# Moving the rounding of the context blocks from GpSimd to ScalarE, and cutting GpSimd's subtraction into four pieces

### What does this kernel compute?

```python
kh = _split_heads(k @ w_k.T + b_k)        # k = v = ctx_1024, 25088 x 512; 16 heads of 32
vh = _split_heads(v @ w_v.T + b_v)
scores = jnp.einsum('bhqd,bhkd->bhqk', qh, kh) / jnp.sqrt(jnp.float32(d_k))
attn = jax.nn.softmax(scores, axis=-1)
out = jnp.einsum('bhqk,bhkd->bhqd', attn, vh)
...
return out @ w_o.T + b_o
```

### What does the change do?

ScalarE now rounds the blocks from the third on, 512 columns at a time: one `Copy` after the exponential of slots 3, 7, 11 and 15 and the high part of the keys that follows it. GpSimd subtracts 512 columns after each of these. The first two blocks stay with GpSimd, in pieces of 512 columns. The semaphore `split_done` becomes two, one for high and one for low pieces; who waited for the split block now waits for its four low pieces.

```diff
-                sp.wait_ge(split_done, 2 * r.count(b) + 2)
+                sp.wait_ge(ctx_lo_done, CT * (r.count(b) + 1))
...
             def split_blocks(r):
+
                 def split_block(b, first, last, load):
                     if load:
-                        pool.wait_ge(k_made, G * (r.count(b) + 1))
-                        pool.wait_ge(v_made, KT * (r.count(b) + 1))
-                        split(r, after(b, 2))
+                        for c in range(CT):
+                            pool.wait_ge(ctx_hi_done, CT * (r.count(b) + 2) + c + 1)
+                            pool.tensor_tensor(c_sb[:, b[1], 1, c], staging[:, b[1], c],
+                                               c_sb[:, b[1], 0, c].bitcast(F32), ALU.subtract).then_inc(ctx_lo_done, 1)
...
                         if g == 0:
-                            pe.wait_ge(split_done, 2 * r.count(nxt) + 2)
+                            pe.wait_ge(ctx_lo_done, CT * (r.count(nxt) + 1))
...
             def attend(r):
+                def context_hi(b, c, first):
+
+                    if c == 0:
+                        act.wait_ge(ctx_loaded[b[1]], 16 * (after(b, 2)[0] + r.past_loads[b[1]] + 1))
+                        act.wait_ge(k_made, G * (r.count(b) + 1))
+                        act.wait_ge(v_made, KT * (r.count(b) + 1))
+                        if first:
+                            act.wait_ge(ctx_lo_done, CT * (r.past + 2))
+                    act.activation(c_sb[:, b[1], 0, c], staging[:, b[1], c], ACT.Copy).then_inc(ctx_hi_done, 1)
+
                 def exp_block(b, first, last, load):
                     for s in range(SLOTS):
                         exps(r, b, s, first)
                         if s % KT == KT - 1 and not last:
                             key_hi(r, after(b), s // KT, False, 7)
+                        if s % KT == KT - 1 and load:
+                            context_hi(b, s // KT, first)
                 over_blocks(act, exp_block)
```

More of the change, by code:

```diff
@@ L247, in perceiver_layer @@
         ctx_loaded = [sem("ctx_loaded0"), sem("ctx_loaded1")]
-        split_done, acc_zeroed, ones_row_set = sem("split_done"), sem("acc_zeroed"), sem("ones_row_set")
+        ctx_hi_done, ctx_lo_done = sem("ctx_hi_done"), sem("ctx_lo_done")
+        acc_zeroed, ones_row_set = sem("acc_zeroed"), sem("ones_row_set")
         k_made, kh_done, kl_done, v_made, v_done = (sem("k_made"), sem("kh_done"), sem("kl_done"), sem("v_made"),
@@ L386, in move @@
                 over_blocks(sp, move_block)
-                sp.wait_ge(split_done, 2 * (r.past + NB))
+                sp.wait_ge(ctx_lo_done, CT * (r.past + NB))
                 sp.dma_start(wo_sb, wo_d.rearrange("(c p) n -> p c n", p=P)).then_inc(tail_loaded["wo"], 16)
@@ L452, in split @@
                 pool.wait_ge(ctx_loaded[b[1]], 16 * (b[0] + r.past_loads[b[1]] + 1))
[L453 to L456, removed]
+                for c in range(CT):
+                    pool.tensor_tensor(c_sb[:, b[1], 0, c], staging[:, b[1], c], ones[:, 0:1].to_broadcast([P, BLK]),
+                                       ALU.mult).then_inc(ctx_hi_done, 1)
+                for c in range(CT):
+                    pool.wait_ge(ctx_hi_done, CT * r.count(b) + c + 1)
+                    pool.tensor_tensor(c_sb[:, b[1], 1, c], staging[:, b[1], c], c_sb[:, b[1], 0, c].bitcast(F32),
+                                       ALU.subtract).then_inc(ctx_lo_done, 1)
             def split_blocks(r):
@@ L617, in begin @@
             def begin(r):
-                pe.wait_ge(split_done, 2 * r.past + 2)
+                pe.wait_ge(ctx_lo_done, CT * (r.past + 1))
                 for kind, n in STEPS:
```

### What did one profiled run look like?

One profiled execution on the slowest core, in us unless ns is written; L12 is line 12 of the kernel. 1 busy time (PEld: TensorE's weight loads), 2 busy tenths in 40 slices (PEclk: granted clock), 3 DMA queues, 4 the chain that ended last, 5 costly groups with the idle time before them and its releaser, 6 DMA issues.

```text
span 2178.3 us, 39872 instructions
## 1 busy us (share of the span) xinstructions
PE 2044.9 (94%) x15011; PEld 1575.2 (72%) x15011; DVE 1703.8 (78%) x1360; ACT 977.1 (45%) x1078; POOL 583.2 (27%) x129
## 2 busy tenths in 40 slices
PE   6999999999999999999999999999999999993977
PEld 5777777777777777777777777777777777762965
DVE  5778787787878878778787787877878778777676
ACT  2444444444444444444444444444444444452440
POOL 5331131311313113132131321312213122103761
PEclk8999999999999999999999999999999999995978
DMA  5434434444344443444434444344443444444220
GB/s 168 112 105 106 125 91 111 106 106 125 89 111 109 106 125 85 111 112 106 125 82 111 115 106 117 88 111 118 106 116 87 111 121 105 108 155 156 78 77 10
DMA packets 111651, 234.72 MB, mean 108 GB/s; under 512 B 20065, under 2 KB 21761, under 8 KB 104321
## 3 DMA queue, kind: packets, MB, share of 16 engines
q1 hardware_dynamic: 111618, 234.29, 41.1%
HBM read 77.95 MB, written 0.54 MB: 36 GB/s over the span
## 4 chain that ended last, share of the span: by engine, by line
PE 67%; DVE 17%; issue 12%; ACT 3%; DMA 1%; DVEq 0%; SPq 0%; ACTq 0%
PE ps L573 19%; PE ps L570 17%; PE ps L612 13%; PE ps L600 13%; DVE arena L1110 10%; ACT arena L905 2%; DVE k_split L1095 2%; PE ps L788 1%; PE ps L844 1%; DVE arena_r L1267 1%; PE ps L766 1%; DVE ctx_split L1089 1%; PE ps L876 1%; DMA arena<-in_wq 1%; DVE route L1315 0%
## 5 line engine op out<-in xcount | busy, mean ns | idle before, releaser
L1110 DVE TENSOR_TENSOR arena<-arena 128x1024 f32<-128x1024 f32 x784 | 1270.4, 1620 | 348.6 <-ACT arena L905 303.6
L905 ACT ACTIVATE arena<-ps 128x1024 f32<-128x1024 f32 x784 | 761.4, 1024 | 695.3 <-PE ps L600 590.5
L573 PE MATMUL ps<-ctx_split,w_split 128*128 128x512 f32 x2352 | 578.3, 395 | 40.1 <-DVE k_split L1095 40.1
L447 POOL TENSOR_TENSOR ctx_split<-staging,ones 128x2048 fp32r<-128x2048 f32 x49 | 199.8, 4077 | 1386.3 <-DMA staging<-in_ctx 1336.6
L570 PE MATMUL ps<-w_split,ctx_split 128*128 128x512 f32 x2352 | 570.3, 391 | 0.0
L573 PEld LDWEIGHTS ps<-ctx_split,w_split 128*128 128x128 f32 x2352 | 429.9, 189 | 132.5 <-DVE k_split L1095 49.4
L570 PEld LDWEIGHTS ps<-w_split,ctx_split 128*128 128x128 f32 x2352 | 428.6, 188 | 81.2
L600 PEld LDWEIGHTS ps<-q_stack,k_stack 97*128 97x128 f32 x3136 | 412.7, 190 | 99.1 <-issue 80.3
L600 PE MATMUL ps<-q_stack,k_stack 97*128 97x256 f32 x3136 | 458.9, 289 | 1.5 <-ACT arena L905 0.8
L612 PE MATMUL ps<-arena 128*32 128x256 f32 x6272 | 379.9, 382 | 0.0
L612 PEld LDWEIGHTS ps<-arena 128*32 128x32 f32 x6272 | 183.3, 109 | 169.5 <-issue 67.8
(11 more groups left out here) (201 smaller groups left out, 601.8 us busy)
## 6 DMA issues: line engine op xcount, KB each, us to landing
k_stack<-k_split SPq DMA_DIRECT2D x1176, 128.0 KB, 2.4
staging<-in_ctx SPq DMA_DIRECT2D x49, 1024.0 KB, 4.8
wup<-in_wup SPq DMA_DIRECT2D x1, 4096.0 KB, 16.1
wgate<-in_wgate SPq DMA_DIRECT2D x1, 4096.0 KB, 13.8
wdown<-in_wdown SPq DMA_DIRECT2D x1, 4096.0 KB, 24.1
wup<-in_wproj SPq DMA_DIRECT2D x2, 2048.0 KB, 10.4
wgate<-in_wproj SPq DMA_DIRECT2D x1, 2048.0 KB, 8.2
oproj<-in_oproj SPq DMA_DIRECT2D x1, 2048.0 KB, 13.4
```

The lines of the kernel that those rows point to most:

```text
L447: return pool.tensor_tensor(dst, src, ones[:, 0:1].rearrange("p (o n) -> p o n", o=1).to_broadcast([P, CT, BLK]), ALU.mult)
L573: mm = pe.matmul(ps[:, bank, :], w_sb[:, w, c, n * P:(n + 1) * P], c_sb[:, b[1], s, c, :], start=(i == 0), stop=(i == len(terms) - 1))
L905: act.activation(probs[:, s % 4], ps[:, 2 * (s % 2):2 * (s % 2) + 2, :], ACT.Exp, scale=SCALE).then_inc(exp_done, 1)
L1110: v.tensor_tensor(acc[:, HG * g:HG * (g + 1), :], acc[:, HG * g:HG * (g + 1), :], probs[:, s % 4], ALU.add).then_inc(summed, 1)
```

### How long did it take before?

| what | value |
|---|---|
| time, median of 3 runs | 2182.72 us (2180.98 to 2183.13) |
| span of the profiled execution | 2178.3 us |
| TensorE busy | 2044.9 us, 94% |
| VectorE busy | 1703.8 us, 78% |
| ScalarE busy | 977.1 us, 45% |
| GpSimd busy | 583.2 us, 27% |
| GpSimd's rounding, 128x2048, 49 times | 4077 ns each |
| GpSimd's subtraction, 128x2048, 49 times | 5466 ns each |
| VectorE's addition, 128x1024, in one block | 1209 ns at least, 1226 ns median, 5446 ns at most |
| VectorE idle before the first addition of the block that begins at 1008.72 us | 2.04 us |
| ScalarE's high part of the keys, 128x512, in that block | 690 ns |

### What happened to the run time?

Run time went up by 1.7%.

| what | before | after |
|---|---|---|
| time, median | 2181.85 us (4 runs) | 2219.52 us (4 runs, 2218.77 to 2220.35) |
| ratio | | 1.0173, 95% interval 1.016 to 1.0185: 1.7% slower |
| span of the profiled execution | 2178.3 us | 2217.3 us |

The account below looks back on a forecast made before the run. The prediction took TensorE, busy 94% of the span, to bound the blocks. It summed 2182.7 - 53 (stall gone) + 7 (value projection's wait) = 2137 us, between 2124 and 2158 us, with a chance of 0.92 for faster.

Parts of the forecast that it names:

- ScalarE's copies, 0.7 us at most, fit into its idle time: On ScalarE, by the key high part: the new copies, 0.7 us at most, were to fit into its idle time.
- The stall of TensorE behind GpSimd and VectorE: Group 1's key projection, late behind VectorE additions beside GpSimd: 1.13 us stall goes in each of 47 blocks, minus 53 us.
- The wait of the value projection for the last piece, plus 7 us: At the block's end the value projection waits for the last piece: 0.1 to 0.2 us a block, with refilling, plus 7 us.
- The other outcome that was named: At block's end, last piece takes some 2.5 instead of 1.2 us; value projection waits about 1.4 us; 2195 us; slower: 0.04.

### Why was the prediction wrong?

The forecast was 2137 us, 2.1% faster; the kernel became 1.7% slower, 2219.5 us.

- **Main cause of the outcome.** ScalarE, which works in order, was made to wait in every block for a context load that SyncE issues behind twelve key transfers and that lands only some 12.6 us into the block. The wait was 3.9 to 4.8 us in every block but the first, 201.4 us in 46 blocks. It held the exponentials of slots 4 and 5 back, and TensorE with them: a block lost 1.93 us against undisturbed groups, where the kernel before lost 1.14 us, and 0.79 us more in each of 47 blocks is the 37 us by which the kernel became slower. With the load alone issued earlier the changed kernel took 2128.45 us; with its load left late and the copies moved behind the landing 2126.81 us. With only this wait put into the kernel before, and no copy, that kernel rose from 2181 to 2337.1 us in one run, more than the changed kernel, as the late additions there also ran into GpSimd's two long instructions. So the wait costs, and the copies do not.
- **The step that failed: that ScalarE's copies, 0.7 us at most, fit into its idle time.** Their length did: 0.62 us each, and the copies together fitted without loss once nothing held them up. But the step priced only the duration and not what the first copy waits for. The load's place could be read before: SyncE issued it at 1006.94 us, and GpSimd's rounding began at 1012.47 us, released by it. The first copy stands behind the key high part that ran from 1007.04 to 1007.73 us, so ScalarE would come to it 4.7 us too soon.
- **The misreading under it.** The forecast, like the table of the time before, took the block to begin at 1008.72 us, the start of the group in which GpSimd's split ran. That was group 1. The block began one group earlier, at 999.25 us, and the split came so late in it because it too had waited for the load. The key projection that stalled at 1023.91 us, which the forecast put in group 1, belonged to group 2.
- **The stall of TensorE behind GpSimd and VectorE: right, and it went.** Before, two additions of VectorE took 8.94 us beside GpSimd's 9 us, and the key projection waited 0.87 us a block on average. After, an addition takes 1,240 ns on average, and that wait is gone. The forecast gain of 53 us is what the kernel would have had: the changed kernel without the new wait ran 53 us under the one before, 2128.45 against 2181.18 us. The Trainium skill's page "SBUF — State Buffer", section "SBUF: two separate sides", says that a VectorE operation with two SBUF inputs and a GpSimd operation that reads SBUF exclude each other for whole instructions. The trace before agrees: an addition grew from 1.23 to as much as 5.45 us when GpSimd's subtraction of 5.46 us stood before it.
- **But its cause was named too narrowly.** The forecast blamed GpSimd's length. With the load issued earlier, and GpSimd's two long instructions as they were, the kernel before took 2126.78 us, no slower than the best changed one. The pair still delayed two additions to 6.79 us, at a place where VectorE has the slack. So the late load also stood behind the stall of before, and cutting GpSimd's work was not needed to remove it.
- **The wait of the value projection for the last piece, plus 7 us: it cost nothing.** From the start of the key high part to the end of the subtraction the chain took 2.56 us, where the forecast had 2.71 us. The last subtraction ran from 1020.33 to 1021.61 us, and the value projection began to load weights at 1021.74 us, at its usual distance of 0.94 us from the start of the block's scores. The margin was 0.13 us.
- **The other outcome that was named** (GpSimd and VectorE hold each other up, the last piece takes 2.5 us, 2195 us) did not happen: the pieces took 1,278 ns. The loss came from a wait that the forecast had not listed.

The Trainium skill's page "DMA: Bandwidth & Descriptors", section "Rules for kernel authors", advises to issue a DMA early and to wait on its semaphore late. The runs agree: the changed kernel gained 91 us with the load issued earlier and 93 us with the copies, and so the wait, moved later.

### What carries over to other kernels?

Work that moves to another engine takes its waits along. An engine with nothing else to do may wait for a late transfer for nothing, while an in-order engine on the main path pays for all that stands behind the moved instruction. So before pricing a moved instruction by its duration, look up when its inputs arrive and where the block really begins, and compare with the time at which the new engine comes to it. And where a helper engine's work collides with another's, ask first what sets its start: an earlier load removed the same stall without touching either engine.

### What did the runs show of the hardware that was not expected?

- A short ragged stretch can cost TensorE its clock, and not every time. After the change it stood still about 1.3 us and then 0.18 us in one half of the blocks, and 0.6 to 0.9 us and then 0.18 us in the other. Behind seven waits of the longer kind the granted clock fell: 0.62 on average over 4.50 us, between full speed (2.4 GHz) and half (1.2 GHz), so part of that time ran at half. The waits ahead of them (1.28 to 1.47 us) were like those of the other blocks of that half (1.20 to 1.38 us), in which nothing fell. The Trainium skill's page "TensorE: Matmul & The Clock Gate", section "What's actually happening", says that there are only these two levels, and that when the level changes depends on where matmuls fall in a window that runs freely and does not restart with the kernel. The trace is in line with that but does not show it: the falls come at 200, 439, 678 and 916 us, then at 1234, 1473 and 1712 us, mostly 239 us apart, six blocks. What decides in which block the clock falls stays open.
- SyncE took 0.60 us to issue a key transfer of 128 KB (the median of 1,176, before and after the change), where the 1 MB load took 0.34 us. Twelve transfers took 7.6 to 7.7 us, and the load behind them was issued only then.
